# A two-layer graph network: POOL's gathers as a loop of 16 groups with copied indices

## The diff under test

On POOL the first 16 groups of each layer stay written out, and the other 192 run in a hardware loop of 12 turns of 16 groups. In a loop the address of an index can't be a constant, so every fourth group first copies 16 index columns from `src_s`, at an offset held in a register, to a fixed place in `idx`, and waits for that copy; this holds for the 16 groups written out too. Waits for the ring compare with a value that is computed from the loop counter. `idx` has 64 columns, so each place is rewritten once a turn. The other engines are unchanged.

```diff
@@ -33,6 +33,8 @@
 ONE_EXP = 1 << 23
 XR = 7
 XA = 4
+GPT = 16
+IDXN = 4
 
 
 class Shape:
@@ -55,6 +57,7 @@
         self.NB = [-(-b // 2) for b in self.B]
         self.CB = [sum(self.NB[:t]) for t in range(self.NT + 1)]
         self.NF = -(-self.NPAD // T)
+        assert self.NG % GPT == 0
 
     def stage(self, g):
         return next(t for t in range(self.NT) if g < self.END[t])
@@ -96,7 +99,7 @@
 
     def wait(eng, s, value):
 
-        if value > 0:
+        if not isinstance(value, int) or value > 0:
             eng.wait_ge(s, value)
 
     def hold(eng):
@@ -170,7 +173,7 @@
         ringv = [ring0, ring1]
         stg = [ring[:, i * XR * D:(i + 1) * XR * D].bitcast(F16).rearrange("p (j d) -> p j d", j=XR)
                for i in range(2)]
-        idx = sb("idx", [P, 1], I32)
+        idx = sb("idx", [P, GPT * SUB], I32)
         ohbuf = sb("ohbuf", [P, 8 * SUB * W])
         ohv = ohbuf[:, :].bitcast(F16)
         oh0 = ohv[:, 0:4 * SUB * W].rearrange("p (r k n) -> p r k n", r=4, k=SUB)
@@ -247,6 +250,7 @@
         s_extr = sem("extremes_reduced")
         s_flag = sem("flag_ready")
         s_ready = sem("constants_made")
+        s_idx = [sem(f"idx_staged{i}") for i in range(2)]
         s_dve = sem("dve_chain")
         s_t0x = [sem(f"t0_x_loaded{i}") for i in range(NX7)]
         s_t0m = sem("t0_stats")
@@ -564,17 +568,21 @@
                                 .then_inc(l.fb_gathered[u // 4], 16)
                     pool.wait_ge(l.fb_used, NF * ET + 1)
 
-            def gather_group(l, g):
-
-                if g >= l.R:
-                    pool.wait_ge(l.group_summed, g - l.R + 1)
-                    hold(pool)
+            def gather_group(l, it, k16):
+
+                g, per = GPT * it + k16, GPT // IDXN
+                wait(pool, l.group_summed, g - l.R + 1)
+                if k16 % IDXN == 0:
+                    o, n = k16 * SUB, IDXN * SUB
+                    pool.tensor_copy(idx[:, o:o + n], src_s[:, bass.ds(g * SUB, n)]).then_inc(s_idx[l.i], 1)
+                    pool.wait_ge(s_idx[l.i], per * it + k16 // IDXN + 1)
+                hold(pool)
                 for k in range(SUB):
-                    c = g * SUB + k
+                    o = k16 * SUB + k
                     pool.indirect_dma_start(
-                        out=l.ring[:, g % l.R, k, :], out_offset=None, in_=l.table,
-                        in_offset=bass.IndirectOffsetOnAxis(ap=src_s[:, c:c + 1], axis=0))\
-                        .then_inc(l.gathered[g % l.R], 16)
+                        out=l.ring[:, k16 % l.R, k, :], out_offset=None, in_=l.table,
+                        in_offset=bass.IndirectOffsetOnAxis(ap=idx[:, o:o + 1], axis=0))\
+                        .then_inc(l.gathered[k16 % l.R], 16)
 
             for l in L:
                 if l.i == 0:
@@ -585,12 +593,15 @@
                     pool.wait_ge(s_hpw, 16 * NT)
                 hold(pool)
                 general_gather(l)
-                for g in range(NG):
-                    if g == l.at_reduce:
+                for k in range(GPT):
+                    if k == l.at_reduce:
                         pool.wait_ge(l.mags_ready, 1)
                         pool.partition_all_reduce(l.magr[:, :], l.mag[:, :], P, RMAX)\
                             .then_inc(l.mags_reduced, 1)
-                    gather_group(l, g)
+                    gather_group(l, 0, k)
+                with pool.Fori(1, NG // GPT) as it:
+                    for k in range(GPT):
+                        gather_group(l, it, k)
 
 
         @block.tensor
```

## The program it belongs to

```python
# x: (6250, 256); src, dst: (106250,), sorted by dst
# layer 0
msg = layernorm(x)[src] * edge_weight1
agg = segment_sum(msg, dst) / maximum(deg, 1)
x = x + concat([agg, layernorm(x)]) @ W.T + b
x = x + moe0(layernorm(x))            # 8 experts, top 2, 256 -> 512 -> 256
# layer 1
h = relu(layernorm(x) @ Wp.T + bp)
agg = sqrt(segment_sum(edge_weight[:, None] * (h ** 2)[src], dst))
x = x + h @ W1.T + b1 + agg @ W2.T + b2
x = x + moe1(layernorm(x))            # 8 experts, top 2, 256 -> 256 -> 256
```

## Where the time went without the edit

| | before |
|---|---|
| time, median of 3 runs | 2978.26 us (2974.99 to 2979.23) |
| the profiled execution: time, span | 2972.32 us, 2970.5 us |
| PE busy | 2391.7 us, 81% |
| DVE busy | 1776.1 us, 60% |
| POOL busy | 1667.8 us, 56%, 1678 instructions |
| ACT busy | 1139.4 us, 38% |
| gathers (L574) | 1664, 1639.6 us busy, mean 985 ns |
| mean granted clock of PE | 0.931 |

### One profiled run, no edit

How to read it: one execution, slowest core, us unless ns; L and a number is a source line. 1 busy time by engine, 2 the same in 40 slices (tenths; PEclk the granted TensorE clock), 3 DMA queues, 4 the chain that set the end, 5 groups by cost and what they waited for, 6 DMA issues and landing times.

```text
span 2970.5 us, 47385 instructions
## 1 busy us (share of the span) xinstructions
PE 2391.7 (81%) x17983; PEld 1379.3 (46%) x17983; DVE 1776.1 (60%) x4296; ACT 1139.4 (38%) x1835; POOL 1667.8 (56%) x1678
## 2 busy tenths in 40 slices
PE   0148989989898898989999964578888888888897
PEld 0134544445454454544455743444444444444455
DVE  8575756666665665756666644355556555556665
ACT  3033434434343443434445541033334333334456
POOL 3676364463735537365343007777777777777730
PEclk9999999999999999999999985589999989889999
DMA  5633232232423324232222021222222222222210
GB/s 197 233 114 97 63 105 76 82 108 61 125 62 95 90 68 122 63 108 74 70 83 62 11 86 51 62 62 70 58 62 69 69 69 69 58 63 69 64 45 10
DMA packets 115789, 237.80 MB, mean 80 GB/s; under 512 B 30290, under 2 KB 69580, under 8 KB 115044
## 3 DMA queue, kind: packets, MB, share of 16 engines
q0 software_dynamic: 66560, 163.68, 20.0%
q1 hardware_dynamic: 48996, 71.05, 7.0%
HBM read 208.95 MB, written 25.67 MB: 79 GB/s over the span
## 4 chain that ended last, share of the span: by engine, by line
PE 36%; POOL 31%; issue 14%; DVE 10%; DMA 6%; ACT 3%; DVEq 0%; POOLq 0%; SPq 0%; ACTq 0%
POOL ring L574 31%; PE psY L697 13%; PE psH L667 11%; DMA ring<-table,src_s 5%; PE psM L761 3%; PE psE L649 3%; DVE hsc L1255 2%; DVE hid L1250 2%; ACT hid L1432 1%; PE psE L657 1%; PE psC L674 1%; PE psM L721 1%; PE psM L713 1%; DVE stats L1270 1%; DVE t0st L882 1%
## 5 line engine op out<-in xcount | busy, mean ns | idle before, releaser
L574 POOL DMA_INDIRECT ring<-table,src_s x1664 | 1639.6, 985 | 1129.4 <-issue 626.6
L1432 ACT ACTIVATE hid<-psH,b,scl 128x512 f32<-128x512 f32 (+2 forms) x672 | 486.5, 724 | 1231.7 <-PE psH L667 1229.8
L697 PE MATMUL psY<-hsc,wbuf 128*128 128x512 f16 (+2 forms) x4032 | 894.3, 359 | 56.5 <-DVE hsc L1255 51.6
L667 PE MATMUL psH<-xnT,wbuf 128*128 128x512 f16 (+2 forms) x4032 | 917.9, 366 | 0.8 <-ACT cT L1425 0.8
L1250 DVE TENSOR_TENSOR hid<-hid,psC 128x512 f32<-128x512 f32 (+2 forms) x672 | 416.2, 619 | 456.4 <-ACT hid L1432 390.5
L697 PEld LDWEIGHTS psY<-hsc,wbuf 128*128 128x128 f16 x4032 | 367.8, 99 | 486.5 <-DVE hsc L1255 104.1
L667 PEld LDWEIGHTS psH<-xnT,wbuf 128*128 128x128 f16 x4032 | 379.0, 102 | 320.3 <-issue 40.2
L1091 DVE TENSOR_TENSOR acc<-acc,psE 128x120 f32 (+1 forms) x416 | 98.5, 237 | 536.0 <-PE psE L657 296.3
L1255 DVE TENSOR_TENSOR hsc<-hid,hsc 128x512 f16<-128x512 f32 (+2 forms) x672 | 417.1, 621 | 0.3 <-ACT hsc L1439 0.3
L657 PE MATMUL psE<-ohbuf,ring 128*128 128x40 f32 x1664 | 255.6, 309 | 186.1 <-DMA ring<-table,src_s 186.1
L1439 ACT ACTIVATE hsc<-hid 128x512 f16<-128x512 f32 (+2 forms) x672 | 379.6, 565 | 3.3 <-DVE hid L1250 3.3
(11 more groups left out here) (154 smaller groups left out, 1691.1 us busy)
## 6 DMA issues: line engine op xcount, KB each, us to landing
ring<-table,src_s POOLq DMA_INDIRECT x1664
wbuf<-w_in SPq DMA_DIRECT2D x2, 4096.0 KB, 21.1
wbuf<-x_in SPq DMA_DIRECT2D x7, 896.0 KB, 11.9
table<-ring SPq DMA_DIRECT2D x7, 896.0 KB, 3.6
feat<-table SPq DMA_DIRECT2D x11, 512.0 KB, 4.1
xin<-x_in SPq DMA_DIRECT2D x11, 512.0 KB, 3.9
x_d<-x SPq DMA_DIRECT2D x11, 512.0 KB, 3.5
xin<-x_d SPq DMA_DIRECT2D x11, 512.0 KB, 4.3
```

The lines of the kernel that those rows point to most:

```text
L574: pool.indirect_dma_start(out=l.ring[:, g % l.R, k, :], out_offset=None, in_=l.table, in_offset=bass.IndirectOffsetOnAxis(ap=src_s[:, c:c ...
L667: last = mm(psH[n % 2][:, 0:TT[t]], l.w1(e, i, k, c), x[:, j, k, 0:TT[t]], start=(k == 0 and m == 0), stop=(k == KD - 1 and m == 2))
L697: last = mm(psY[d][:, 0:TT[t]], l.w2(e, i, c, d), hsc[n % 2][:, j, 0:TT[t]], start=False, stop=(n == l.M - 1 and m == 2))
L1432: f(hid[n % 4][:, 0:TT[t]], psH[n % 2][:, 0:TT[t]], (ACT.Relu, ACT.Gelu)[l.i], scale=l.un_up, bias=l.b1[:, n // l.HC, n % l.HC:n % l.HC + ...
```

## On the chip

The edit cost 2.4% of the run time.

The changed kernel takes 3051.48 us (median of 8 runs, 3047.46 to 3054.52); the kernel before, timed beside it, 2978.94 us. The ratio is 1.024, interval [1.0229, 1.0251]: 72.5 us slower. The profiled spans are 3048.7 and 2970.5 us, 78.2 us apart.

A forecast was written before the change was run, and what follows sets the result against it. POOL's gathers were taken to bound the kernel for more than half of their number. Copies and turns add 62 us a layer, 124 us in all; 56% exposed gives 69, with more layer 0 gathers about 77: 3055 us, range 3005 to 3120.

The forecast's parts named there:

- The direction: Whole kernel: slower 0.83, faster 0.10, within 0.2% 0.07.
- The size of a copy: On POOL between gathers: two gaps of 0.30 us and some 0.2 us between, 0.8 us a copy, 42 us a layer.
- The loop's turns: On POOL: one to two hitches sized like the longest gather's excess, about 1.7 us each; 12 turns make 20 us a layer.
- The register arithmetic: For POOL's waits: should mostly run while the gather before it is busy, as the present waits do, leaving no wider gap.
- The exposed share: 56% of the gathers lie on the chain, so 69 of 124 us added count; in layer 0 part falls into slack.
- 8 us on top: Slower gathers draw a few more of layer 0 onto the chain, taking 69 us to about 77 us.
- The other side: Gathers' mean excess, 65 us in all, is fetch a loop avoids, copies under 0.3 us: near 2960 us; faster 0.10.

## Looking back

### Why the prediction was right

**The cause.** The kernel is 72.5 us slower (3051.5 against 2978.9 us) because POOL waits for the completion of each of its 104 index copies before it may issue the next gather. Written out without the loop, with the same copies, the kernel takes 3050.5 us; with twice the copies 3113.1 us; with the same copies issued four groups ahead, so that nothing waits for them, 2988.7 us. About 60 us, five sixths of the loss, are thus the wait with the restart of the gathers behind it, and 12 us what remains with the copies ahead.

**The time.** 3055 us were predicted, 3051.5 measured, with slower at 0.83. The direction rested on the right step: POOL's gathers run back to back where the change acts, and a copy with a wait can't hide among them. Without the wait it nearly does: it then adds 0.07 us.

**The size of a copy** was estimated at 0.8 us, as two gaps of 0.30 us and 0.2 us of work. The trace shows 0.65 us more from gather to gather (0.20 us copy and 0.75 us behind it, in place of a gap of 0.30), so 34 us for the 52 copies of a layer, not 42. Nine gaps of 1.6 to 2.0 us ahead of the second gather behind a copy, four in layer 0 and five in layer 1, weren't foreseen; over the usual 0.30 us they add about 13 us in all, and they vanish with the wait.

**The loop's turns** were priced at 1.7 us, 40 us for 24 turns. This term was wrong: they cost nothing that shows, since 3050.5 us without the loop and 3051.5 us with it agree within their intervals. A turn's own instructions take some 0.13 us on POOL's sequencer, and run ahead: in layer 1 a branch ran 13 us before the copy that it led to, and that copy started as the gather before it ended. The size was taken from an unrelated event, a slow gather. The register arithmetic leaves no wider gap either, as the prediction said.

**The exposed share** was wrong in the other direction. The prediction took the 56% of the gathers that stood on the chain as the share of the added time that reaches the end, on the ground that POOL waits for the ring in layer 0 (499 us). But layer 0 changed alone takes 3012.3 us, 35.7 us over the kernel before, of about 40 us added there on POOL. Eleven waits of 36.7 to 46.2 us make 417 of the 499 us. They fall between the bursts of gathers, while PE is at other work, and they are no slack: a burst that takes longer shortens the next wait but little. Timeline of POOL at the same tile, before and then after:

```profile
1359.17 1.24 POOL L574 DMA_INDIRECT ring<-table,src_s  x1 [36.74 <-PE psE L653]
```

```profile
1391.82 0.20 POOL L577 COPY idx<-src_s 128x16 int32 x1 [35.68 <-PE psE L664]
```

The ten waits of this kind take 36.7 to 38.8 us before, 37.1 in the mean, and 35.7 to 37.5 after, 36.4 in the mean. Within a burst PE waits for the gathers group by group, and that wait grew. PE's waits for layer 0's gathers (us in all, times, longest), before and then after:

```profile
PE psE L649 <- DMA ring<-table,src_s: 159.9, 78, 22.4
```

```profile
PE psE L660 <- DMA ring<-table,idx: 189.1, 86, 22.4
```

ACT copies a tile's gate weights (`cT`) once a tile, which shows layer 0's pace. Timeline of ACT, two of these copies that stand nine tiles apart, before and then after:

```profile
346.74 0.59 ACT L1425 ACTIVATE cT<-psM 72x512 bf16<-72x512 bf16 x1 [0.22 <-PE psM L783]
...
1488.01 0.59 ACT L1425 ACTIVATE cT<-psM 72x512 bf16<-72x512 bf16 x1 [0.22 <-PE psM L783]
```

```profile
357.30 0.59 ACT L1436 ACTIVATE cT<-psM 72x512 bf16<-72x512 bf16 x1 [0.22 <-PE psM L794]
...
1527.05 0.59 ACT L1436 ACTIVATE cT<-psM 72x512 bf16<-72x512 bf16 x1 [0.22 <-PE psM L794]
```

A tile takes 1141.3 / 9 = 126.8 us before and 1169.8 / 9 = 130.0 us after, 3.2 us more. A tile's 17 groups hold about four copies, 2.8 us at 0.65 us each, and the three longer gaps in these nine tiles add 0.6 us a tile: nearly all of it is lost. In the nine tiles PE is also busy for 1054 us instead of 1042, at a mean granted clock of 0.96 instead of 0.98; as the waits between the bursts, which PE ends, didn't grow, this doesn't show as a cause.

**So the sum came out by luck, by two errors that cancel:** too much added, and too small a share of it at the end. It was 124 us added, 56% exposed and 8 us on top, 77 us. The runs and traces give 104 copies at 0.65 us, 68 us, and 13 us of longer gaps: 81 us added, of which 72.5 us, nearly nine tenths, reach the end; with the 8 us that the gathers themselves take longer, four fifths.

**The other side**, that part of the gathers' excess over their median is instruction fetch which a loop avoids, found nothing: the mean gather took 985 ns before, 990 ns with the loop and 991 ns with the copies but written out.

### What to carry to other kernels

A small operation among back-to-back instructions can cost what its completion wait costs, not what it computes: here 0.65 us for a copy of 0.20 us, and 0.07 us when it is issued a few steps ahead, which turned 72 us of loss into 12. A hardware loop on an engine whose instructions take about a microsecond was free here, for 24 turns; look for the cost in what the loop forces on its operands. And the share of a resource on the chain is not the share of a delay that reaches the end: where the consumer waits for each item of a burst, as here, nearly all of it does.

### What was not expected of the hardware

Behind every 13th copy that is waited for in layer 0, and every 11th in layer 1 from the first or second on, the gap before the second gather is 1.6 to 2.0 us instead of 0.30 (0.85 us once). The count is one of copies: it is the same with and without a loop, and with twice the copies, where 17 such gaps come instead of nine. They disappear when the copies are issued ahead. What they are stays open.

A copy between two gathers needn't add its own time: with its wait met, a copy of 0.20 us leaves 0.37 us between the gathers where there are 0.30 us without one.
